# One gather in 54 of a graph kernel's second layer replaced by row transfers of two engines; the radial split and its loads rearranged

**Profiler page.** How to read it: one execution, slowest core, us unless ns; L and a number is a source line. 1 busy time by engine, 2 the same in 40 slices (tenths; PEclk the granted TensorE clock), 3 DMA queues, 4 the chain that set the end, 5 groups by cost and what they waited for, 6 DMA issues and landing times.

```text
span 3885.3 us, 121831 instructions
## 1 busy us (share of the span) xinstructions
PE 3593.0 (92%) x41545; PEld 3180.9 (82%) x41545; DVE 2433.5 (63%) x6163; ACT 509.8 (13%) x1191; POOL 2912.2 (75%) x3079
## 2 busy tenths in 40 slices
PE   7888889899999999999799999999999999999998
PEld 6888778888888888888687777777788888888887
DVE  6656556556666666666465566655566666666665
ACT  2000000001111111111111111111122221222122
POOL 7777777777777777777677777777777777777776
PEclk9999999999999999999899999999999999999999
DMA  6555555555555555555333333333333333333333
GB/s 169 141 136 141 136 140 140 140 137 150 151 149 152 147 149 148 153 147 149 86 78 78 79 78 78 79 78 78 79 84 87 85 85 87 85 85 85 86 85 75
DMA packets 508924, 436.28 MB, mean 112 GB/s; under 512 B 163464, under 2 KB 459378, under 8 KB 508626
## 3 DMA queue, kind: packets, MB, share of 16 engines
q0 software_dynamic: 147360, 251.69, 26.6%
q10 hardware_dynamic: 185546, 112.77, 10.6%
q1 hardware_dynamic: 175935, 70.68, 7.7%
HBM read 410.72 MB, written 24.06 MB: 112 GB/s over the span
## 4 chain that ended last, share of the span: by engine, by line
POOL 40%; issue 25%; PE 22%; DMA 7%; SPq 2%; DVE 2%; ACTq 1%; DVEq 1%; POOLq 1%; ACT 1%
POOL work L268 40%; PE psum_all L1075 10%; PE psum_all L323 5%; PE psum_all L327 4%; DMA work<-in_x,idx 3%; PE psum_all L457 2%; DMA work<-y_dram,idx 1%; DMA work<-in_src 1%; SPq L760 1%; DMA idx<-in_src 1%; DVEq L192 1%; DMA work<-in_x 1%; DVE work L282 0%; PE psum_all L476 0%; ACT work L416 0%
## 5 line engine op out<-in xcount | busy, mean ns | idle before, releaser
L268 POOL DMA_INDIRECT work<-y_dram,idx x1563 | 1482.7, 949 | 495.1 <-issue 445.0
L268 POOL DMA_INDIRECT work<-in_x,idx x1507 | 1428.5, 948 | 459.5 <-issue 431.6
L323 PE MATMUL psum_all<-work 128*128 128x128 f32 x6252 | 939.8, 287 | 224.0 <-DVE work L313 98.1
L323 PEld LDWEIGHTS psum_all<-work 128*128 128x128 f32 x6252 | 807.4, 194 | 380.0 <-DVE work L313 167.5
L1075 PE MATMUL psum_all<-work 128*128 128x160 f32 x5488 | 872.6, 309 | 0.2
L1075 PEld LDWEIGHTS psum_all<-work 128*128 128x128 f32 x5488 | 774.3, 192 | 19.7 <-issue 2.9
L309 DVE TENSOR_TENSOR work<-psum_all,work 128x384 f32<-128x384 f32 x521 | 290.7, 558 | 639.0 <-DMA work<-y_dram,idx 635.2
L1148 PE MATMUL psum_all<-fc,work 100*128 100x192 f32 x3126 | 650.5, 345 | 0.0
L1148 PEld LDWEIGHTS psum_all<-fc,work 100*128 100x128 f32 x3126 | 496.2, 190 | 90.9 <-issue 90.9
L1301 DVE TENSOR_TENSOR work<-work,psum_all 128x768 f32<-128x768 f32 (+1 forms) x476 | 437.5, 919 | 164.5 <-PE psum_all L1075 152.3
L1008 ACT ACTIVATE work<-psum_all 100x384 f32<-100x384 f32 x521 | 255.1, 490 | 1322.3 <-PE psum_all L1125 1302.4
(11 more groups left out here) (107 smaller groups left out, 1365.9 us busy)
## 6 DMA issues: line engine op xcount, KB each, us to landing
work<-in_x ACTq DMA_DIRECT2D x448, 240.0 KB
work<-y_dram,idx POOLq DMA_INDIRECT x1563
work<-in_x,idx POOLq DMA_INDIRECT x1507
rad_dram<-work SPq DMA_DIRECT2D x261, 45.0 KB
work<-rad_dram SPq DMA_DIRECT2D x521, 22.5 KB
work<-rad_dram SPq DMA_DIRECT2D x521, 15.0 KB
work<-rad_dram SPq DMA_DIRECT2D x521, 7.5 KB
work<-in_radial SPq DMA_DIRECT2D x87, 90.0 KB
```

The source lines that it names most:

```text
L268: pool.indirect_dma_start(gat[q][:, k, :], None, table, bass.IndirectOffsetOnAxis(idx[h][:, t:t + 1], 0)).then_inc(landed[q], 16)
L323: pe.matmul(bank[0].rearrange("p (j n) -> p j n", j=4), rows[:, k, 0:P], hots[:, k, 1:5, :], start=(k == 0), stop=(k == K - 1))
```

**Timings so far.**

| | before |
|---|---|
| median of 3 runs | 3902.88 us (3895.11 to 3903.6) |
| the profiled execution's own time | 3887.15 us |
| its span in the profile | 3885.3 us |
| busy: TensorE, weight load | 3593.0 us (92%), 3180.9 us (82%) |
| busy: VectorE, ScalarE, GpSimd | 2433.5 us (63%), 509.8 us (13%), 2912.2 us (75%) |
| 16 DMA engines, GpSimd's indirect queue | 26.6% of their span |
| 16 DMA engines, the queues of the two other issuers | 10.6% and 7.7% |

**Computes.**

```python
# layer 0: messages from x[src] and edge_attr_4, summed by dst; h = linear(sum)
x = _layernorm(x + _L0_gnn_ref(x, edge_attr_4, W1, W2, W3, W4, W5, Ws, Wv, edge_index))
# layer 1
h = jax.nn.relu(edge_length_embedded @ W_fc1 * (1.0 / np.sqrt(N_BASIS))) * RELU_GAIN   # (E,10) @ (10,100)
w = h @ W_fc2 * (1.0 / np.sqrt(N_RADIAL))                                              # (E,192)
l0, l1 = _fctp_scalar_attr(x0, x1, a, W_l1_0, W_l1_1)                                  # y, by node
y0 = l0[edge_src]; y1 = l1[edge_src]
m0 = w0 * y0 * e0
m1 = (w1 * y0)[:, :, None] * e1[:, None, :]
m2 = (w2 * e0)[:, :, None] * y1
m3 = w3 * jnp.einsum('eud,ed->eu', y1, e1) * INV_SQRT3
s0 = jax.ops.segment_sum(m0, edge_dst, num_segments=N) * inv      # s1, s2, s3 alike
...
x = _layernorm(x + concatenate([si0 + 0.5 * o0, (si1 + 0.5 * o1).reshape(N, 3 * MUL1)], axis=1))
```

**Change tried.** Of each run of the second layer, the last tile of the last block isn't gathered by GpSimd any more. Its 128 rows come one by one, 64 by DMAs that SyncE issues and 64 by ScalarE, four at each of 16 of the run's 18 blocks, into a buffer of its own (`gat_run`); the row numbers are loaded once a run and read into registers. The run's last block uses `gat_run` in both layers. In the first layer the radial split is made in the last two blocks of a chunk, not in blocks 1 to 4, and SyncE stores it and loads the next input early in the chunk that follows. In the second layer the radial operand comes by one DMA in place of three, 90 rows in place of 60 (each of three parts three times), and all engines' loops are unrolled by three chunks.

```diff
+BY_SP, BY_ACT = range(2)
+ROWS = (64, 64)
+LEFT_OUT = (PICKED, 1)
+
...
+SLOTS = slots(*((n, q, 4) for n in range(RUN) for q in range(U) if n < 2 or q < 4))
...
-        rad = [carve(BE // 2, 6 * NB).bitcast(BF16) for _ in range(U)]
+        rad = [carve(BE // 2, 9 * NB).bitcast(BF16) for _ in range(U)]
+        gat_run = by_edge_tile(D)
...
+        def gat_of(pick, q):
+
+            return gat_run if picking(pick, q) else gat[q]
+
...
+        def row_numbers(engine, by, i):
+
+            lo = (0, ROWS[BY_SP])[by]
+            engine.dma_start(row_idx[by], a["src"][bass.ds(i * 2 + PICK_HALF, 1), lo:lo + ROWS[by], H - 1:H].rearrange("o p t -> o (p t)"),
+                             allow_slow_non_contiguous=True)\
+                  .then_inc(row_idx_loaded[by], 16)
+
+        def fetch_rows(engine, by, i, pick, point):
+
+            lo, n = SLOTS.get((pick[0], point), (0, 0)) if pick is not None else (0, 0)
+            if n and lo == 0:
+                wait_apart(engine, row_idx_loaded[by], pick[1] * 16 + 16)
+                wait_apart(engine, z_ready, i * U)
+            for m in range(lo, lo + n, 8):
+                end = min(m + 8, lo + n)
+                _, rows = nc.values_load_multi_w_load_instructions(
+                    row_idx[by][0:1, m:end], engines=[(SP, ACTIVATION)[by]], min_val=0, max_val=N - 1,
+                    skip_runtime_bounds_check_because="an edge's source is a node")
+                for e, row in enumerate(rows, (0, ROWS[BY_SP])[by] + m):
+                    engine.dma_start(gat_run[e:e + 1, K - 1, :], y_dram[bass.ds(row, 1), :]).then_inc(rows_landed[by], 16)
+
+        def wait_rows(engine, pick):
+
+            for by in (BY_SP, BY_ACT):
+                wait_apart(engine, rows_landed[by], pick[1] * (16 * ROWS[by]) + 16 * ROWS[by])
+
+        def gather_block(pool, i, q, first, table, loaded, landed, freed, pick, tiles=range(K)):
...
-            for k in range(skipped, K):
+            for k in tiles:
                 t = q % 3 * K + k
-                pool.indirect_dma_start(gat[q][:, k, :], None, table, bass.IndirectOffsetOnAxis(idx[h][:, t:t + 1], 0)).then_inc(landed[q], 16)
+                pool.indirect_dma_start(gat_of(pick, q)[:, k, :], None, table, bass.IndirectOffsetOnAxis(idx[h][:, t:t + 1], 0)).then_inc(landed[q], 16)
 
...
-            for lo, n in ((0, 3), (3, 2), (5, 1)):
-                sp.dma_start(dst[lo * NB:(lo + n) * NB, :], rad_dram[bass.ds(c, 1), 0:n].rearrange("o m b e -> (o m b) e"))\
-                  .then_inc(semaphore, 16)
+            sp.dma_start(dst,
+                         rad_dram[bass.ds(c, 1), :].rearrange("o m b e -> o (m b) e").to_broadcast([3, 3 * NB, BE])).then_inc(semaphore, 16)
 
...
                     if not last:
-                        refill_indices(sp, i, 0, idx_loaded[0], gathered[0], pick)
-                    else:
+                        refill_indices(sp, 0, i, 0, pick)
+                    if tile is not None:
+                        nodes0.load(sp, tile, a["x"])
+                    if not first:
+                        radial_out(i - 1)
+                        radial_in(i)
+                    if last:
                         sp.wait_ge(pick_done, PICK_CREDIT + RUNS * len(GROUPS))
                         for n, t in enumerate(LAST):
                             nodes0.load(sp, t, a["x"], n)
                     if first:
                         sp.dma_start(rel[:, SOON:].bitcast(I32), a["dst_tiles"][:, SOON:]).then_inc(rel_rest_loaded, 16)
                         sp.dma_start(sh[:, SOON:], a["sh"][:, SOON:]).then_inc(sh_rest_loaded, 16)
-                    if tile is not None:
-                        if not early(tile, 1):
-                            nodes0.store(sp, tile - 1)
-                        nodes0.load(sp, tile, a["x"])
                     if not last:
-                        refill_indices(sp, i, 1, idx_loaded[0], gathered[0], pick)
-                    radial_out(i)
-                    if not last:
-                        radial_in(i + 1)
+                        refill_indices(sp, 0, i, 1, pick)
+                    if tile is not None and not early(tile, 1):
+                        nodes0.store(sp, tile - 1)
+                    if last:
+                        radial_out(i)
                     if last and tile is not None:
                         nodes0.store(sp, tile)
...
+                    if pick is not None and pick[0] == 0:
+                        row_numbers(sp, BY_SP, i)
                     for q in blocks(last):
 
                         if not (first and q < 3) and not (last and q >= LASTQ - 3):
                             sp.wait_ge(hid_lin_done, i * U + (q - 2))
                             load_radial(sp, rad[(q + 3) % U], i * U + (q + 3), rad_loaded[(q + 3) % U])
                         if q % 3 == 2 and not last:
-                            refill_indices(sp, i, q // 3, idx_loaded[1], gathered[1], ())
+                            refill_indices(sp, 1, i, q // 3, pick)
                         if q == 2 and tile is not None:
                             if not early(tile, 1):
                                 nodes1.store(sp, tile - 1)
                             nodes1.load(sp, tile, pre_dram)
+                        fetch_rows(sp, BY_SP, i, pick, q)
...
+                act.wait_ge(nodes0.y_stored, 16 * NT)
 
                 def body(i, first, last, tile, pick):
+                    if pick is not None and pick[0] == 0:
+                        row_numbers(act, BY_ACT, i)
                     for q in blocks(last):
                         c, s = i * U + q, q % 2
                         if not (last and q == LASTQ - 1):
                             relu(c + 1, 1 - s)
                         if tile is not None and q == 1:
                             nodes1.stage_sums(act, tile, added=(added[1], i * U))
+                        fetch_rows(act, BY_ACT, i, pick, q)
...
-                        if q == 1:
+                        if q == blocks(last)[-2]:
                             dve.wait_ge(rad_in_loaded, i * 16 + 16)
                             if not first:
                                 dve.wait_ge(rad_stored, i * 48)
-                        if 1 <= q <= 4:
-                            split(dve, rad_in, rad_rest, rad_parts, none0, rad_split, q - 1, i + 1)
+                        if q in blocks(last)[-2:]:
+                            for m in ((0, 1), (2, 3))[q == blocks(last)[-1]]:
+                                split(dve, rad_in, rad_rest, rad_parts, none0, rad_split, m, i + 1)
...
-                        dve.wait_ge(gathered[1][q], i * (16 * K) + 16 * K)
+                        dve.wait_ge(gathered[1][q], landed_by(1, i, q, pick))
+                        if picking(pick, q):
+                            wait_rows(dve, pick)
                         dve.wait_ge(w_done, c + 1)
-                        weighted_rows(dve, prod[s], w_of[s], gat[q]).then_inc(z_ready, 1)
+                        weighted_rows(dve, prod[s], w_of[s], gat_of(pick, q)).then_inc(z_ready, 1)
```

More of the change, by code:

```diff
@@ L14 @@
 AX = mybir.AxisListType
-DVE = mybir.EngineType.DVE
+DVE, SP, ACTIVATION = mybir.EngineType.DVE, mybir.EngineType.SP, mybir.EngineType.Activation
 P = 128
@@ L46, with slots @@
 PICK_HALF = 2 * RUN - 1
+BY_SP, BY_ACT = range(2)
+ROWS = (64, 64)
+LEFT_OUT = (PICKED, 1)
+def slots(*counts):
+    at, lo = {}, 0
+    for n, point, rows in counts:
+        at[n, point] = (lo, rows)
+        lo += rows
+    return at
+SLOTS = slots(*((n, q, 4) for n in range(RUN) for q in range(U) if n < 2 or q < 4))
+assert all(sum(n for _, n in SLOTS.values()) == ROWS[by] for by in (BY_SP, BY_ACT))
 EPS = 1e-5
@@ L82, in build @@
         sum_w = sb("sum_w", [P, 3, D])
-        fc1 = sb("fc1", [6 * NB, NR], BF16)
+        fc1 = sb("fc1", [9 * NB, NR], BF16)
         fc2 = sb("fc2", [NR, NW])
@@ L121, in build @@
         hid = [carve(BE, NR) for _ in range(2)]
-        rad = [carve(BE // 2, 6 * NB).bitcast(BF16) for _ in range(U)]
+        rad = [carve(BE // 2, 9 * NB).bitcast(BF16) for _ in range(U)]
+        gat_run = by_edge_tile(D)
+        used[0] = -(-used[0] // 8) * 8
+        row_idx = [carve(n, 1).bitcast(I32) for n in ROWS]
         pick_rows = [work[:, shared0 + 480 + 480 * n:shared0 + 960 + 480 * n].rearrange("p (r d) -> p r d", d=D) for n in range(3)]
@@ L127, in build @@
         pick_src = pick_diag
-        assert PICKED * P == 256 and prod0 + 1792 <= prod0 + 2 * K * ZW and used[0] == shared0 + 480 * 4
+        assert PICKED * P == 256 and prod0 + 1792 <= prod0 + 2 * K * ZW and used[0] <= KEPT - 24
         used[0] = KEPT
@@ L242, in groups_at, with landed_by @@
             return [] if g is None else [g, g + 1] if g == len(GROUPS) - 2 else [g]
-        def landed_by(i, s, pick):
-            if s < U - 1 or pick == ():
+        def gat_of(pick, q):
+            return gat_run if picking(pick, q) else gat[q]
+        def landed_by(layer, i, s, pick):
```

(62 more changed lines are left out.)

**Forecast.** The prediction took GpSimd's gathers to bound the second layer: 28 fewer at 1.253 us save 35 us, and late refills or rows lose 3 us. Sum: 3902.9 - 35 + 3 = 3871 us, range 3862 to 3893 us.

**After the run.** Slower: a run takes 1.2% more time than it did.

| | before | after |
|---|---|---|
| median | 3902.57 us (4 runs, 3895.11 to 3903.6) | 3948.82 us (4 runs, 3947.97 to 3950.49) |
| ratio | | 1.0118, 95% interval 1.0106 to 1.0131 |
| span in the profile | 3885.3 us | 3947.1 us |
| second layer, first to last gather | 1909.3 to 3866.7, 1957.4 us | 1916.1 to 3927.4, 2011.3 us |

The kernel became 46 us slower where 32 us faster were forecast. In the traces, the second layer should have lost 35 us and gained 54, so 89 us are to be explained, and the first layer is 6.0 us longer as well. The traces differ by more than the medians, 61.8 us against 46: the profiled execution of the kernel before took 3887.15 us, less than any of its four timed runs and 15 us less than their median.

A forecast was written before the change was run, and what follows sets the result against it.

The forecast's parts named there:

- That GpSimd sets the pace, and a gather fewer in each run saves 1.25 us: Second layer: gathers start 1.253 us apart without a gap; 28 fewer lie on the path and save 35 us.
- That TensorE can follow runs that are 1.25 us shorter: Second layer: TensorE's 0.24 us of waiting in each of 18 blocks, 4.3 us a run, exceeds the 1.25 us.
- That ScalarE just fits its row transfers in: Second-layer blocks: four row transfers take about 2.5 us, ScalarE waits 3.37 us before its activation.
- a way to a slower kernel: Rows at 0.9 us each overfill ScalarE's 3.75 us block, TensorE waits for hidden rows; 150 us later, about 4050 us.
- The direction that was given a chance of 0.13: Whole kernel: slower by over 0.2%, chance 0.13, against 0.80 for faster by over 0.2%.
- That SyncE pays for part of its share of the rows with the radial issues saved, and that a few us are lost to late refills: Second layer, SyncE: six radial issues fewer per three blocks offset rows; late refills or last rows lose 3 us.
- A price was put on four rows, about 2.5 us: Row transfers on SyncE and ScalarE: issues of 0.41 and 0.29 us plus a guessed 0.2 us register work a row.
- That the rest of the change costs nothing, as the sum has no term for it: Whole kernel: the sum held only 35 us saved on gathers and 3 us lost, nothing for other parts.
- That the later radial split is worth nothing: First layer: no gain from the later split, as the layer keeps its 1507 gathers.

**Why the prediction was wrong.**

**The cause.** The changed kernel is slower because SyncE's program, which is in order, has hardly any time left in the second layer, and none in its late runs: the last 13 of the 28 runs of 18 blocks, in which finished node tiles add one store and one load to each chunk of 6 blocks. It now issues 64 row transfers of each run beside the radial loads and the refills of GpSimd's indices, and both of these come late. Between 3000 and 3700 us of the kernel after, TensorE waits for radial rows and GpSimd for indices; in the kernel before GpSimd's wait there was 1.5 us:

```profile
PE psum_all L1186 <- DMA work<-rad_dram: 93.6, 92, 2.7
POOL work L318 <- DMA idx<-in_src: 44.1, 33, 2.0
...
POOL work L268 <- DMA idx<-in_src: 1.5, 5, 0.3
```

With SyncE's 64 rows left out and ScalarE's kept, the ratio to before was 0.9952; with ScalarE's left out and SyncE's kept it stayed at 1.0114, against 1.0118 for the change. The stretch of the second layer's gathers, 2011.3 us after the change and 1957.4 before, was 1941.1 and 2003.2 us in these two. Work taken from SyncE in another way did the same: reading its row numbers by eight, with all transfers kept, saved it 5.6 us a run and gave 1953.9 us; three radial issues a block in place of one gave 2084.0 us.

**That GpSimd sets the pace, and a gather fewer in each run saves 1.25 us: right, until another engine takes over.** With no rows fetched and the radial load in three, the first 13 runs, which have no node tiles, last 66.2 to 66.6 us where before they last 67.6. The forecast of 35 us from 28 gathers was never reached, though: that kernel's stretch was 24.7 us shorter than before, and 14.6 us with the radial load in one DMA.

**That TensorE can follow runs that are 1.25 us shorter: right.** In those runs of 66.4 us it does.

**That ScalarE just fits its row transfers in: right.** Its four issues take 1.57 us and the load of numbers 0.48 us, less than the 3.37 us that it waited before. Leaving its rows out changed the ratio by less than the interval. The prediction named a way to a slower kernel, ScalarE's relu coming late and TensorE waiting for it; that isn't what happened. The direction that was given a chance of 0.13 came about by a mechanism that the prediction had at a few us.

**That SyncE pays for part of its share of the rows with the radial issues saved, and that a few us are lost to late refills: this is the step that failed.** The forecast had 3 us for it. With SyncE's rows left out, the stretch of the second layer's gathers was 70 us shorter than after the change, and 62 us shorter than with ScalarE's rows left out in their place. A price was put on four rows, about 2.5 us, and it was good: 3.59 us from one radial load to the next, less 0.90 for the radial load itself (2.69 us for three with no rows between them), is again 2.69 us for the rows. But the price was held only against ScalarE's block, and SyncE's own run was never added up. It could have been, from the timeline of before. SyncE there, start and length:

```profile
2609.60 0.36 SPq L257 DMA_DIRECT2D idx<-in_src  x1
2610.51 3.72 SPq L304 DMA_DIRECT2D work<-rad_dram  x9
2620.84 0.36 SPq L257 DMA_DIRECT2D idx<-in_src  x1
2621.46 3.71 SPq L304 DMA_DIRECT2D work<-rad_dram  x9
```

From the refill at 2609.60 to the end of the nine issues at 2614.23 SyncE works, 4.6 us, and until the next refill at 2620.84 it is free, 6.6 us. That is 6 x 6.6 = 40 us in a run without node tiles, 38.5 in one that is to be 1.25 us shorter, and 35 with them, as store and load take 1.17 us a chunk. By this price the rows need 16 x 2.69 = 43 us and their numbers' load 0.9, and the wide radial load gives back some 6 us (in the traces 23.1 us a run before and 17.2 after). So SyncE comes out with next to nothing to spare without node tiles and about 3 us short with them.

Added up in the trace after, with its waits taken out, SyncE works 64.4 us in a run without node tiles, of which 39.2 are rows and the loads of their numbers, and 71.6 us in a run with them, where 66.3 was wanted. Of the 7.2 us between, 3.5 are the node tiles' stores and loads. Another 2.4 were in no sum: the jump back to the loop's start takes SyncE 2.5 to 3.2 us in these runs, 0.3 in the others. That is 13 x 2.4 = 31 us of SyncE's time, but no run took it away by itself. With the row numbers read by eight, the jump took 2.8 to 3.2 us and the late runs still lasted only 66.7 to 68.9 us, so it adds to SyncE's shortage and isn't the cause alone. What makes the jump long wasn't tested. By the pages, an instruction queue (q14) moved 171 packets after the change, 105 with ScalarE's rows left out, where SyncE's jump is as long, and 34 with no rows fetched, where it is 0.3 us at most; that code is fetched anew at a long jump is likely from this, and no more. Measured, the runs took 66.7 to 68.7 us without node tiles and 71 to 72.6 with. The 13 late runs alone are 13 x 4 = 52 us longer than before, nearly all of the 54 us; the early ones took as long as before, where each should have been 1.25 us shorter.

**That the rest of the change costs nothing, as the sum has no term for it: half right.** The radial load in one DMA of 90 rows relieves SyncE but comes with longer gathers: with no rows fetched, the gathers' time above 0.945 us each was 25.9 us with it and 15.8 us with three loads (5.7 us before the change), and the stretch 10 us longer. That the wide load causes this is likely but rests on one pair of kernels. What holds the late runs of that kernel at 67.1 us, where the early ones need 66.4, wasn't found. With all rows the lengthening is 36.8 us; with the rows of ScalarE or SyncE alone it was 23.9 and 25.3 us, no more than with none. So some 11 us came only when both engines fetched, and why wasn't found.

**That the later radial split is worth nothing: right.** The changed kernel's trace showed a first layer 6.0 us longer, but six other kernels with the same first layer took 1884.9 to 1887.0 us from its first gather to the last, before the change 1886.2. So the 6 us don't come from the later split; that trace was taken on the first occasion, on which the kernel before took 10 to 14 us longer than on the two others. The split wasn't put back in a run of its own.

**What to carry to other kernels.**

Work that is moved from the bounding engine to an "idle" one has to be added up over the whole loop on that engine's instruction stream, issues, register loads and the jump at the loop's end included, and held against its free time in the stage with the most other work, here the one with node tiles; a busy share of compute shows none of it for SyncE. An engine whose program is in order passes its delay to everything behind it: a refill or a prefetch that was safe by 6 us isn't once 2.7 us of issues stand before it in every block. Where rows must be fetched one by one, read many row numbers at once, since a load of 8 took hardly longer than one of 4.

**What the runs showed of the hardware.**

- Reading 4 numbers from SBUF into registers took SyncE 0.804 us and ScalarE 0.483 us (medians of 448); reading 8 took SyncE 0.905 us. On SyncE the load of four numbers is 0.80 of the 2.69 us that four rows cost. It depends on what SyncE issues beside it: with three narrow radial DMAs in place of one wide one the median was 0.555 us.
- One radial issue of 90 rows with a repeated source took 0.763 us, one of the old ones for 10 to 30 rows 0.287 us in the median. With the register work around them, a run's 18 wide loads held SyncE 17.4 us and 54 narrow ones 24.3 us, but 3.8 us of that gain went to slower loads of row numbers and slower row issues.
- The jump back to a loop's start took SyncE 0.2 to 0.3 us in some loops and 2.5 to 3.2 us in others of the same program, always alike in one loop. On ScalarE it took 4.0 to 4.9 us in the early runs after the change and 0.2 to 0.3 us in the late ones. What decides it wasn't tested.
- GpSimd's indirect gathers of the second layer take 0.940 us at least, and some take up to 1.34 us. The time above 0.945 us each was 5.7 us in sum before and 36.8 us after, with the same 128 rows in each; it changed with what other engines issued, by a mechanism that these runs don't show.
